# Three gated expert stages: the routing chain split by token group, with the second group's half placed inside the expert loop

## What was changed

In the three gated stages the logits of the two groups go to two banks of PSUM, and the routing chain is written as 15 steps (`choice`) for one group. Ahead of the loop VectorE runs all 15 steps of the first group and the first two of the second. The other 13 steps of the second group stand between the operations of pairs 2 to 8 of the loop, whose first half is unrolled on VectorE, and the low part of the second group's tokens (`split_x2`) stands in pair 10. At pair 16 the dispatch weights are turned a second time, into `dispT2`. The share of the best two experts is computed with silu and a reciprocal in place of exp, an addition and a reciprocal, so that one activation table serves the chain and the loop. The gelu stage keeps its chain.

```diff
-        dispT = sb("dispT", [P, CH], F32R)
+        dispT, dispT2 = sb("dispT", [P, CH], F32R), sb("dispT2", [P, CH], F32R)
...
-                    nc.tensor.matmul(ps[:, 4 + half, :], picked(quarter(half, p), p % E), dispT[:],
+                    nc.tensor.matmul(ps[:, 4 + half, :], picked(quarter(half, p), p % E), turned_of(l, p // E),
...
-            nc.tensor.matmul(ps[:, 5, 0:NT * E], ones_row[0:1, :], gbias[0:1, l, 0:E].unsqueeze(1).broadcast_to([1, NT, E]),
-                             start=True, stop=False)
             for ch in range(NCH):
                 pe.wait_ge(S("ln_done"), 2 * (2 * l + 1) + ch + 1)
+                bank = logit_bank(l, ch)
+                if ch == 0 or not gelu:
+                    tiles = NT if gelu else NT // 2
+                    nc.tensor.matmul(ps[:, bank, 8 * ch * E:(8 * ch + tiles) * E], ones_row[0:1, :],
+                                     gbias[0:1, l, 0:E].unsqueeze(1).broadcast_to([1, tiles, E]), start=True, stop=False)
                 for b in range(4 * ch, 4 * ch + 4):
 
-                    mm = nc.tensor.matmul(ps[:, 5, b * 2 * E:(b + 1) * 2 * E], xn[:, b * P:(b + 1) * P], gate[:, :, 0:E],
-                                          start=False, stop=(b == BLOCKS - 1))
-            mm.then_inc(S("logits"), 1)
+                    mm = nc.tensor.matmul(ps[:, bank, b * 2 * E:(b + 1) * 2 * E], xn[:, b * P:(b + 1) * P], gate[:, :, 0:E],
+                                          start=False, stop=(b == BLOCKS - 1 or (b == 3 and not gelu)))
+                if ch == 1 or not gelu:
+                    mm.then_inc(S("logits"), 1)
 
...
+            def turn_dispatch(n):
+
+                pe.wait_ge(S("disp_done"), n)
+                for i in range(4):
+                    mm = nc.tensor.transpose(ps[:, 4, i * P:(i + 1) * P],
+                                             disp[:, i].rearrange("p q a e -> p (q a e)").bitcast(F32), ident[:])
+                mm.then_inc(S("disp_turned"), 1)
+
             pe.wait_ge(S("x2_lo"), 4 * l + 2)
             products(0)
 
+            if l == 2:
+                pe.wait_ge(S("chosen"), CHOICE_STEPS * 2 * SILU[l] + 2)
             keep_warm(WARM[l], WARM_BANK[l])
-            pe.wait_ge(S("disp_done"), l + 1)
             if gelu:
                 pe.wait_ge(S("b1_done"), 1)
-            for i in range(4):
-                mm = nc.tensor.transpose(ps[:, 4, i * P:(i + 1) * P],
-                                         disp[:, i].rearrange("p q a e -> p (q a e)").bitcast(F32), ident[:])
-            mm.then_inc(S("disp_turned"), 1)
-            pe.wait_ge(S("dispT_done"), l + 1)
+            turn_dispatch(TURNS[l] + 1)
+            pe.wait_ge(S("dispT_done"), TURNS[l] + 1)
+            if not gelu:
+                pe.wait_ge(S("chosen"), CHOICE_STEPS * (2 * SILU[l] + 1) + 2)
...
+                if p == E and not gelu:
+                    pe.wait_ge(S("hid_done"), base + 2 * p - 1)
+                    turn_dispatch(TURNS[l] + 2)
                 if p >= PLAG:
                     down(p - PLAG)
+                if p == E and not gelu:
+                    pe.wait_ge(S("dispT_done"), TURNS[l] + 2)
                 if p < pairs:
                     spread(p)
+
+        SILU, TURNS, CHOICE_STEPS = (0, None, 1, 2), (0, 2, 3, 5), 16
+
+        def logit_bank(l, ch):
+
+            return 5 if l == GELU_LAYER else 4 + ch
+
+        def turned_of(l, g):
+
+            return dispT2[:] if g and l != GELU_LAYER else dispT[:]
 
...
-            nc.scalar.preload_act_table_set("exp_and_others")
+            nc.scalar.preload_act_table_set("exp_and_others" if gelu else "silu_and_others")
...
-            act.wait_ge(S("second_max"), l + 1)
-            nc.scalar.activation(red[4][:], red[2][:], ACT.Exp).then_inc(S("exp_logits"), 1)
+                act.wait_ge(S("second_max"), TURNS[l] + 1)
+                nc.scalar.activation(red[4][:], red[2][:], ACT.Exp).then_inc(S("exp_logits"), 1)
+            else:
+                share(act, l, 0)
 
...
-            act.wait_ge(S("disp_turned"), l + 1)
+            act.wait_ge(S("disp_turned"), TURNS[l] + 1)
...
-                with nc.scalar.Fori(BODY, U, BODY) as at:
+                for c in range(BODY, 2 * BODY, 2):
+                    pair(0, c)
+                    if c == 12:
+                        share(act, l, 1)
+                mid = U // 2
+                with nc.scalar.Fori(2 * BODY, mid, BODY) as at:
+                    for c in range(0, BODY, 2):
+                        pair(at, c)
+                for c in range(0, BODY, 2):
+                    pair(mid, c)
+                    if c == 0:
+                        act.wait_ge(S("disp_turned"), TURNS[l] + 2)
+                        nc.scalar.activation(dispT2[:], ps[:, 4, :], ACT.Copy).then_inc(S("dispT_done"), 1)
+                with nc.scalar.Fori(mid + BODY, U, BODY) as at:
                     for c in range(0, BODY, 2):
                         pair(at, c)
             for c in range(2):
                 round_hidden(U, c - 2)
+
+        def share(act, l, g):
+
+            tiles = slice(8 * g, 8 * g + 8)
+            act.wait_ge(S("second_max"), 1 * (l > GELU_LAYER) + 2 * SILU[l] + g + 1)
+            nc.scalar.activation(red[4][:, tiles], red[2][:, tiles], ACT.Silu).then_inc(S("share"), 1)
+
+        def choice(dve, l, g, k):
...
+            if k == 0:
+                dve.wait_ge(S("logits"), n + 1 + (l > GELU_LAYER))
+                nc.vector.tensor_reduce(red[0][:, tiles], logits, AX, ALU.max).then_inc(S("chosen"), 1)
...
+            elif k == 8:
+                dve.wait_ge(S("chosen"), at + 8)
+                nc.vector.tensor_scalar(red[2][:, tiles], red[2][:, tiles], -1e-20, None, ALU.min).then_inc(S("second_max"), 1)
+                nc.vector.scalar_tensor_tensor(c, c, 0.0, ranks, ALU.is_equal, ALU.mult).then_inc(S("chosen"), 1)
+            elif k == 9:
+                dve.wait_ge(S("chosen"), at + 9)
+                nc.vector.tensor_reduce(red[3][:, tiles], c, AX, ALU.max).then_inc(S("chosen"), 1)
+                dve.wait_ge(S("second_max"), n + 1 + (l > GELU_LAYER))
+                nc.vector.reciprocal(red[5][:, tiles], red[2][:, tiles]).then_inc(S("gap_inv"), 1)
+            elif k == 10:
+                dve.wait_ge(S("share"), n + 1)
+                dve.wait_ge(S("gap_inv"), n + 1)
+                nc.vector.tensor_tensor(red[4][:, tiles], red[4][:, tiles], red[5][:, tiles], ALU.mult).then_inc(S("chosen"), 1)
+                dve.wait_ge(S("chosen"), at + 10)
+                nc.vector.tensor_tensor(m2, c, over_e(red[3]), ALU.is_equal).then_inc(S("chosen"), 1)
+                dve.wait_ge(S("chosen"), at + 11)
+                nc.vector.tensor_scalar(red[5][:, tiles], red[4][:, tiles], -1.0, 1.0, ALU.mult, ALU.add).then_inc(S("chosen"), 1)
...
+            elif k == 13:
+                dve.wait_ge(S("chosen"), at + 15)
+                nc.vector.tensor_copy(out[:, :, :, 0, :], m1.rearrange("p (i h) e -> p i h e", h=2)).then_inc(S("chosen"), 1)
+            elif k == 14:
+                dve.wait_ge(S("chosen"), at + 16)
+                nc.vector.tensor_tensor(out[:, :, :, 1, :], m1.rearrange("p (i h) e -> p i h e", h=2),
+                                        out[:, :, :, 0, :].bitcast(F32), ALU.subtract).then_inc(S("disp_done"), 1)
+
+        def split_x2(dve, l, ch):
+
+            for h in range(2):
+                rows, other = slice(64 * h, 64 * h + 64), slice(64 - 64 * h, 128 - 64 * h)
+                cols = slice(h * HALF + ch * CH, h * HALF + (ch + 1) * CH)
+                dve.wait_ge(S("x2_hi"), 4 * l + 2 * ch + h + 1)
+                nc.vector.tensor_tensor(x2[other, cols], xn[rows, ch * CH:(ch + 1) * CH],
+                                        x2[rows, cols].bitcast(F32), ALU.subtract).then_inc(S("x2_lo"), 1)
 
...
+            if not gelu:
+                if l == 0:
+                    nc.vector.memset(disp[:, :, 1::2].bitcast(F32), 0.0)
+                split_x2(dve, l, 0)
+                for k in range(15):
+                    choice(dve, l, 0, k)
+                for k in range(2):
+                    choice(dve, l, 1, k)
+                return
...
-            for c in range(0, BODY, 2):
-                pair(0, c)
-            with nc.vector.Fori(BODY, mid, BODY) as at:
+            if gelu:
                 for c in range(0, BODY, 2):
-                    pair(at, c)
+                    pair(0, c)
+                with nc.vector.Fori(BODY, mid, BODY) as at:
+                    for c in range(0, BODY, 2):
+                        pair(at, c)
+            else:
+                for c in range(0, mid, 2):
+                    for half in range(2):
+                        gate(0, c + half)
+                    if 4 <= c < 18:
+                        choice(dve, l, 1, c - 2)
+                    for half in range(2):
+                        weigh(0, c + half)
+                    if 4 <= c < 16:
+                        choice(dve, l, 1, c - 1)
```

(71 more changed lines are left out.)

## The computation

```python
def _L0_ffn_ref(x, gate_w, gate_b, w1, w2, w3):
    ...
    logits = jnp.einsum('bsd,de->bse', x, gate_w) + gate_b
    probs = jax.nn.softmax(logits, axis=-1)
    top_probs, top_idx = jax.lax.top_k(probs, 2)
    top_probs = top_probs / jnp.sum(top_probs, axis=-1, keepdims=True)
    dispatch = jnp.sum(jax.nn.one_hot(top_idx, n_experts, dtype=x.dtype) * top_probs[..., None], axis=-2)
    h1 = jnp.einsum('bsd,edh->bseh', x, w1)
    h2 = jnp.einsum('bsd,edh->bseh', x, w2)
    hidden = jax.nn.silu(h1) * h2
    expert_out = jnp.einsum('bseh,eho->bseo', hidden, w3)
    return jnp.einsum('bseo,bse->bso', expert_out, dispatch)
```

## Baseline

| what | value |
|---|---|
| median of three runs | 746.64 us |
| profiled execution, its own time | 749.64 us |
| profiled execution, span | 747.9 us |
| mean granted TensorE clock, share of full speed | 0.928 |
| TensorE matmul busy | 662.3 us (89%) |
| VectorE busy | 464.4 us (62%) |
| ScalarE busy | 441.2 us (59%) |
| GpSimd busy | 351.3 us (47%) |
| GpSimd `hid_lo` (line 606) | 275.2 us in 216 operations, 1296 ns each |

### Profiler output for the unedited kernel

The page is one execution under the profiler, slowest core; times in us unless marked ns, Lnnn a source line. Parts: engine busy times, 40 slices in busy tenths (PEclk is TensorE's granted clock), DMA queues, the critical chain, the costliest instruction groups (busy, mean ns, idle before and its releaser), DMA issues. The chain is left out here.

```text
span 747.9 us, 10776 instructions
## 1 busy us (share of the span) xinstructions
PE 662.3 (89%) x3348; PEld 497.0 (66%) x3348; DVE 464.4 (62%) x792; ACT 441.2 (59%) x870; POOL 351.3 (47%) x333
## 2 busy tenths in 40 slices
PE   7799978889999984797898887899999898999996
PEld 5477746567887864565655455678878576788784
DVE  4958942258788870502545443777787726877876
ACT  3788742355666653595667642766666635666664
POOL 5000002305877763102358634157878642687774
PEclk9689999999999995597989979999999989999999
DMA  2400003200000002010240032100000030000001
GB/s 40 71 1 2 1 1 71 43 0 1 1 0 1 0 1 28 12 41 1 41 72 0 1 70 53 19 0 1 1 0 1 0 71 1 0 1 1 0 1 28
DMA packets 33645, 12.78 MB, mean 17 GB/s; under 512 B 18041, under 2 KB 33537, under 8 KB 33601
## 3 DMA queue, kind: packets, MB, share of 16 engines
q1 hardware_dynamic: 32721, 11.42, 8.4%
q10 hardware_dynamic: 880, 0.79, 0.6%
HBM read 9.65 MB, written 0.52 MB: 14 GB/s over the span
## 5 line engine op out<-in xcount | busy, mean ns | idle before, releaser
L606 POOL TENSOR_TENSOR hid_lo<-area,hid_hi 128x512 fp32r<-128x512 f32 x216 | 275.2, 1296 | 137.1 <-ACT hid_hi L571 136.7
L564 ACT ACTIVATE area<-ps 128x512 f32<-128x512 f32 x192 | 104.4, 596 | 107.4 <-PE ps L445 107.3
L724 DVE TENSOR_TENSOR area<-ps,area 128x512 f32<-128x512 f32 x224 | 144.2, 686 | 31.9 <-PE ps L458 29.6
L712 DVE TENSOR_TENSOR area<-ps,area 128x512 f32<-128x512 f32 x192 | 123.7, 686 | 58.1 <-PE ps L445 58.0
L571 ACT ACTIVATE hid_hi<-area 128x512 fp32r<-128x512 f32 x224 | 129.6, 632 | 7.7 <-DVE area L724 7.7
L442 PE MATMUL ps<-x,w_hi 128*128 128x512 f32 x416 | 133.0, 401 | 0.0
L445 PE MATMUL ps<-x,w_lo 128*128 128x512 f32 x416 | 132.4, 400 | 0.0
L475 PE MATMUL ps<-hid_hi,dn 128*128 128x512 f32 x224 | 93.9, 419 | 11.5 <-POOL hid_lo L606 10.2
L410 POOL TENSOR_TENSOR w_lo<-raw_up,w_hi 128x1024 fp32r<-128x1024 f32 x13 | 31.5, 2442 | 134.6 <-ACT dn L402 134.6
L442 PEld LDWEIGHTS ps<-x,w_hi 128*128 128x128 f32 x416 | 79.4, 192 | 19.0 <-ACT area L561 0.5
L445 PEld LDWEIGHTS ps<-x,w_lo 128*128 128x128 f32 x416 | 79.3, 191 | 19.1
(11 more groups left out here) (307 smaller groups left out, 861.4 us busy)
## 6 DMA issues: line engine op xcount, KB each, us to landing
raw_up<-in_L_ffn_w SPq DMA_DIRECT2D x24, 256.0 KB, 4.6
raw_dn<-in_L_ffn_w SPq DMA_DIRECT2D x6, 256.0 KB, 5.7
raw_up<-in_L_ffn_W SPq DMA_DIRECT2D x2, 256.0 KB, 4.0
out<-X SPq DMA_DIRECT2D x2, 256.0 KB, 3.1
area<-area SPq DMA_DIRECT2D x1, 508.0 KB
area<-area SPq DMA_DIRECT2D x1, 448.0 KB
X<-in_x ACTq DMA_DIRECT2D x1, 256.0 KB, 3.6
X<-in_x SPq DMA_DIRECT2D x1, 256.0 KB, 5.0
```

Of the source, the lines that this page charges most:

```text
L564: nc.scalar.activation(act_s[:, c % 2, :], ps[:, c % 2, :], ACT.Silu).then_inc(S("act_done"), 1)
L606: nc.gpsimd.tensor_tensor(hid_lo[:, c % NB, :], hid[:, c % NB, :], hid_hi[:, c % NB, :].bitcast(F32), ALU.subtract).then_inc(S("hid_lo"), 1)
L712: nc.vector.tensor_tensor(gated[:, c % NB, :], ps[:, 2 + c % 2, :], act_s[:, c % 2, :], ALU.mult)\
L724: nc.vector.tensor_tensor(hid[:, c % NB, :], ps[:, 4 + c % 2, :], gated[:, c % NB, :], ALU.mult)\
```

## A guess before measuring

The prediction took VectorE's routing chain to bound each gated stage's head and TensorE the loop. From 746.6 us, about 10 us of gain and 14 us of cost gave 750.6 us, expected between 739 and 759 us.

## Measured

Run time went up by 0.64%.

The changed kernel takes 752.73 us (median of 20 runs, 744.13 to 754.57) against 747.73 us for the kernel before (20 runs, 743.42 to 749.36). The ratio is 1.0064, with a 95% interval of 1.0042 to 1.0085: slower by about 5 us. Single executions of the two kernels spread over 10.4 and 5.9 us, so one execution says little about a difference of this size. The profiled executions took 753.76 and 749.64 us.

A forecast was written before the change was run, and what follows sets the result against it.

The forecast's parts named there:

- The estimate of the chain: Head of each gated stage: with half the tokens the routing chain on VectorE takes some 5.5 us instead of 7.06 us.
- the first spread comes 1.8 us earlier per stage: Head of each of three gated stages: the shorter routing chain brings the first spread forward by about 1.8 us.
- The clock given back behind the head: First two spreads of stages 1 and 3: a shorter TensorE wait leaves the clock higher, returning some 1.5 us in each.
- The collision with GpSimd at the head of stage 3: The chain's last operation, 1.38 us beside a GpSimd operation, misses it by ending earlier: about 1.7 us gained.
- The chain's steps in the loop: Loop of each gated stage: steps wait for GpSimd or delay it, and crowded pairs overflow the slack: 3.5 us lost per stage.
- The forecast's reason, that most steps read two operands from SBUF: In the loop: such steps wait for GpSimd, at work 2.56 us of a pair, or delay it; part of 3.5 us per stage.
- The second turning: Pair 16 of each gated stage's loop: the turning and its copy lie on TensorE's path and cost 1.2 us.

## Afterwards

### Why the forecast was met, and which of its steps failed

**Main cause.** The kernel became 5 us slower (752.73 against 747.73 us) because the loop over the experts in each gated stage gained work that stops TensorE, some 2 us a stage, while the heads of the stages, which the change was to shorten, hardly became shorter. (A head is the stretch from a stage's first normalised tokens to the first spread, the product that spreads a routing weight over the partitions.) In stage 4 the first half of the loop grew by 1.94 us, from 51.95 to 53.89 us, and the head shrank by only 0.17 us, from 11.72 to 11.55 us. In that head the routing chain did end 2.1 us earlier, but TensorE's own work became 2.0 us longer, so that its warming products (matmuls whose results nobody uses, which fill its wait for the chain) now ended last. With the warming cut from 14, 8 and 14 products to 6, 0 and 6, the heads of the three stages became 1.61, 2.35 and 1.81 us shorter and the kernel took 748.03 us, a ratio of 1.001 (0.998 to 1.0041) to the kernel before.

**The forecast sum** was 10 us of gain against 14 us of cost, 750.6 us, slightly slower. Direction and size came out close, but both terms were too large by about 8 us, so their errors cancelled, which is luck. In the trace the gain is 1.6 us (2.16 us behind the heads in stages 1 and 3, less 0.59 us that the three heads grew by in sum) and the cost 6 us (three times 2 us).

**The step that failed: the first spread comes 1.8 us earlier per stage.** The estimate of the chain was good, 5.30 us measured in stage 4 against 5.5 us. What failed was the step from the chain to TensorE. TensorE had run out of warming products before the old chain ended, by 1.96 us in stage 4, and the forecast took its work ahead of the spread as unchanged. Had it been, the warming would have ended 8.4 us into the head of stage 4, about when the new chain ended (8.2 us), and most of the 1.8 us would have come; that is an estimate from the two traces. But the warming began 7.08 us into the head instead of 5.06 us. The chain ended at 633.89 us, and the turning (the transposition of the dispatch weights, which the spread needs) began at 635.93 us, behind the warming. The heads moved by -0.18, +0.94 and -0.17 us instead of -1.8 each.

Of the 2.02 us in stage 4, 0.81 us lie ahead of the first product, where the logits now stand in two runs with a second bias product, and 1.21 us in the first products with the weight matrices. Their pairs took up to 1.05 us instead of 0.63 us, because the granted clock, at 1.00 through this head before, was at half for part of it now (mean 0.85). That the split of the logits makes the clock fall is not shown, as no run has the rest of the change without it. The +0.94 us of stage 3 belong to the profiled execution, whose mean clock was 0.69 in that head: two kernels with the same head took 13.14 us at 0.74 and 12.63 us at 0.86, against 13.57 us before.

**The clock given back behind the head** was forecast as 1.5 us in stages 1 and 3. The first two intervals between spreads together went from 7.40 to 6.32 us and from 7.47 to 6.39 us, 1.08 us each. The forecast put the low clock down to TensorE's wait for the chain. But in stage 4 the kernel before had the same wait, 1.96 us, and full clock behind it. And the half-clock stretch was not removed: it had moved into the head, where it held up the first products.

**The collision with GpSimd at the head of stage 3**, forecast at 1.7 us, did go from the chain: the last operation took 0.29 us instead of 1.38 us. It gave no time, since the turning came only 4.17 us after it, behind the slowed products and the warming.

**The chain's steps in the loop** were forecast at 3.5 us a stage. They and the token split (the low part of the second group's tokens, moved into pair 10) cost 1.1 us (0.82 and 0.25 to 0.34 us). That VectorE's steps wait for GpSimd was right, but the size was not: most waits fit in the slack. In stage 4 a 128x128 operation with two operands took 0.99 us in the loop instead of 0.29 us ahead of it, and the interval between spreads around it stayed at 3.25 us. The forecast's reason, that most steps read two operands from SBUF, also missed the operation that did cost time: a 128x8 one that reads a single operand. It took 1.25 us beside GpSimd's work against 0.17 us alone and ended as GpSimd's operation did (659.13 and 659.10 us), and with a reduction of the same size in its place (0.15 us) the interval between spreads fell from 4.08 to 3.26 us. The Trainium skill, page "SBUF — State Buffer", section "Who interferes with whom", says that an operation of this kind, when it runs in a two-port mode, locks GpSimd out or waits for it through a whole instruction, while a reduction on this chip never contends. The two durations agree with that, though no run here shows which mode was used.

**The second turning**, of the second group's weights at pair 16, was forecast at 1.2 us a stage and cost 0.9 us (0.76 and 0.12 us); without it the interval before pair 16's spread fell from 4.03 to 3.26 us.

**What it adds up to.** With less warming, the reduction and no second turning the kernel took 741.80 us, 0.9945 (0.991 to 0.9981) of the kernel before: a gain of some 4 us by the ratio and 6 us by the medians. In the traces the three stages gave up 12.31 us against the changed kernel. The three edits account for 10.8 us of that; 1.4 us goes with a higher mean clock in the head of stage 3 (0.84 against 0.65 with less warming alone), which no edit accounts for. This kernel sizes the costs and is not a finished one, as the reduction and the missing turning leave out part of the work.

### What to carry to other kernels

Filler work that covers a wait has the length of that wait built into it, and also the time at which it starts. When the wait is shortened or the work ahead of the filler grows, look whether the filler now ends last, and cut it with the same change. A gain on one engine's chain is a gain only as far as the other engine's own work leaves room: here both moved by 2 us, in opposite directions. Work that is moved into a loop's slack should be placed operation by operation against the operations of the engine that it may have to wait for: the busy shares fit here (VectorE 2.57 us of 3.25 us), and one tiny operation between two long ones of GpSimd still cost 0.82 us.

### What the runs showed of the hardware that was not expected

Beside running GpSimd operations of about 1.3 us, a two-operand VectorE operation on 128x128 elements, issued at 657.68 us as one of them ended, took 0.28 us, while the 128x8 operation 0.2 us behind it waited and took 1.25 us. Another two-operand operation on 128x128 elements, issued at 647.05 us inside a GpSimd operation, took 0.99 us. So it was not size that decided which of them waited; the moment of issue made the difference between the two large ones. And the head of stage 4 had part of its first products at half clock in all five traces in which TensorE's logits stand in two runs (a mean of 0.82 to 0.85), where it had been at 1.00 before.
